# The next tile's q/k/v projection moved to the start of the down phase

### What does this kernel compute?

```python
def reference(x, ln_g, ln_b, w_qkv, w_out, w_gate, w_up, w_down):
    xn = layernorm(x)                                  # 16 x 4096 rows of 1024
    # attention branch
    qk, v = split(layernorm(xn) * ln_g + ln_b) @ w_qkv.T   # 512 + 512 columns, q == k
    q, k = rotate(qk * 64 ** -0.5), rotate(look_around(qk))
    sim  = where(mask, NEG, q @ k.T)                   # 128 x 384 per window and head
    att  = (softmax(sim) @ look_around(v)) @ w_out.T
    # feed-forward branch
    xq   = act_quant(xn)
    h    = silu(xq @ tern(w_gate).T) * (xq @ tern(w_up).T)  # 4096 wide
    ffn  = act_quant(h) @ tern(w_down).T
    return x + att + ffn
```

### What was edited?

The projection of tile t + 1 moves from behind the down products to ahead of them, into banks 2 and 3 of `pF`, which gate/up block 6 used last, with one head's scores behind each half. The shares of down between the values move with it: values of head 0 come behind the second share and not the fifth, those of head 7 behind the ninth and not the twelfth. On VectorE `take_qk` goes between the row maxima of heads 4 and 5, `take_v` between those of heads 5 and 6. A fourth buffer for v keeps the one that is written apart from the three that are read. SyncE and ScalarE keep their order.

```diff
             def project(t, half):
                 if half == 0:
                     e.wait_ge(LdXn, 16 * (t + 1))
                     if t:
-                        e.wait_ge(Vqk, t)
+                        e.wait_ge(Ss, 8 * t - 1)
                 elif t:
-                    e.wait_ge(Vv, t)
+                    e.wait_ge(Vp, 8 * t - 1)
...
-                    mm = e.matmul(out=pS[half][:], lhsT=xn2T[:, k * 128:(k + 1) * 128],
+                    mm = e.matmul(out=bank(2 + half) if t else pS[half][:], lhsT=xn2T[:, k * 128:(k + 1) * 128],
...
 def values(tp, h):
-                if h == 0 and 2 in cs:
+                if h == 0 and tp + 2 < NT:
+                    e.wait_ge(Vqk, tp + 3)
+                    e.wait_ge(Vv, tp + 3)
+                elif h == 0 and 2 in cs:
                     e.wait_ge(Vv, tp + 2)
-                if h == 4 and tp + 1 < NT:
-                    e.wait_ge(Vp, 8 * (tp + 2))
...
+                for half in range(2):
+                    if t + 1 < NT:
+                        project(t + 1, half)
+                    if tp >= 0:
+                        scores(tp, 4 + half)
                 if tp >= 0:
                     for s in range(12):
                         down(tp, shares[s], shares[s + 1])
-                        if s < 4:
-                            scores(tp, s + 4)
-                        if s >= 4:
-                            values(tp, s - 4)
+                        if s < 2:
+                            scores(tp, s + 6)
+                        if 1 <= s <= 8:
+                            values(tp, s - 1)
...
-                if t + 1 < NT:
-                    project(t + 1, 0)
-                    project(t + 1, 1)
                 if tp >= 0:
                     output(tp)
...
 # VectorE
                 if tp >= 0:
-                    for h in range(3, NH):
-                        row_max(tp, h)
+                    row_max(tp, 3)
+                    row_max(tp, 4)
+                if t + 1 < NT:
+                    take_qk(t + 1)
+                if tp >= 0:
+                    row_max(tp, 5)
+                if t + 1 < NT:
+                    take_v(t + 1)
+                if tp >= 0:
+                    row_max(tp, 6)
+                    row_max(tp, 7)
                 if t < NT:
                     chunk_max(t, 7)
...
                     h_scale(t)
                     quantise_h(t, 0)
                 if tp >= 0:
                     weigh(tp, 0)
                 if t < NT:
                     quantise_h(t, 1)
                 if tp >= 0:
                     weigh(tp, 1)
-                if t + 1 < NT:
-                    take_qk(t + 1)
-                    take_v(t + 1)
                 if tp >= 0:
                     add_up(tp)
```

More of the change, by code:

```diff
@@ L152, in build_nc @@
         xqT.append(sb("xqT1", [128, D], BF16))
-        vaug += [sb(f"vaug{i}", [128, 8 * 65], BF16) for i in (1, 2)]
+        vaug += [sb(f"vaug{i}", [128, 8 * 65], BF16) for i in (1, 2, 3)]
         qkraw = sb("qkraw", [128, 1024], BF16)
@@ L446, in scores @@
                     e.wait_ge(Vrot, tp + 2 if 2 in cs else tp + 1)
[L447 to L451, removed]
+                if 8 * tp + h >= 4:
                     e.wait_ge(Sx, 8 * tp + h - 3)
-                elif tp:
-                    e.wait_ge(Sx, 8 * (tp - 1) + h + 5)
                 for c in cs:
@@ L473, in values @@
                                   lhsT=expT[h % 4][:, c * 128:(c + 1) * 128],
-                                  rhs=vaug[(tp + c - 1) % 3][:, h * 65:(h + 1) * 65],
+                                  rhs=vaug[(tp + c - 1) % 4][:, h * 65:(h + 1) * 65],
                                   start=(c == cs[0]), stop=(c == cs[-1]))
@@ L888, in take_qk @@
                 e.wait_ge(Tqk, t + 1)
-                e.tensor_tensor(out=by_head(qk2[:])[:, :, 0:64], in0=by_head(pS[0][:]),
+                e.tensor_tensor(out=by_head(qk2[:])[:, :, 0:64], in0=by_head(bank(2) if t else pS[0][:]),
                                 in1=by_head(bias[:, 0:512]), op=OP.add).then_inc(Vqk, 1)
@@ L893, in take_v @@
                 e.wait_ge(Tv, t + 1)
-                e.tensor_tensor(out=by_head(vaug[t % 3][:])[:, :, 0:64], in0=by_head(pS[1][:]),
+                e.tensor_tensor(out=by_head(vaug[t % 4][:])[:, :, 0:64], in0=by_head(bank(3) if t else pS[1][:]),
                                 in1=by_head(bias[:, 512:1024]), op=OP.add).then_inc(Vv, 1)
@@ L921, in vector_engine @@
             e.wait_ge(Vwq, 16)
-            for i in (1, 2):
+            for i in (1, 2, 3):
                 chained(e.memset(vaug[i][:].rearrange("p (h c) -> p h c", c=65)[:, :, 64:65], 1.0))
```

### Where does the old version spend its time?

The page is one execution under the profiler, slowest core; times in us unless marked ns, Lnnn a source line. Parts: engine busy times, 40 slices in busy tenths (PEclk is TensorE's granted clock), DMA queues, the critical chain, the costliest instruction groups (busy, mean ns, idle before and its releaser), DMA issues.

```text
span 3471.5 us, 54594 instructions; the slowest of 8 cores (3460.8 to 3471.5 us)
## 1 busy us (share of the span) xinstructions
PE 3169.3 (91%) x16878; PEld 1486.5 (43%) x16878; DVE 2370.2 (68%) x4511; ACT 1386.5 (40%) x1857; POOL 31.2 (1%) x36
## 2 busy tenths in 40 slices
PE   2035699999999999999999999999999999999998
PEld 0012344444444444444444444444444444444443
DVE  1645666777667776776677676776677677776674
ACT  3854433343333333343334333343334333333332
POOL 0011000000000000000000000000000000000000
PEclk7567899999999999999999999999999999999999
DMA  9566444344333443344434443343334443434332
GB/s 302 181 202 192 121 87 96 78 95 94 92 86 84 93 91 88 83 96 89 97 75 92 90 92 86 85 93 90 89 82 95 91 97 82 88 92 92 86 79 71
DMA packets 756576, 355.11 MB, mean 102 GB/s; under 512 B 719683, under 2 KB 719812, under 8 KB 754116
## 3 DMA queue, kind: packets, MB, share of 16 engines
q1 hardware_dynamic: 747588, 318.06, 39.1%
q0 software_dynamic: 8704, 33.56, 2.9%
HBM read 142.81 MB, written 33.55 MB: 51 GB/s over the span
## 4 chain that ended last, share of the span: by engine, by line
PE 85%; DMA 7%; DVE 2%; issue 2%; ACT 2%; SPq 2%; DVEq 0%; ACTq 0%; POOLq 0%
PE pF L429 25%; PE pF L439 25%; PE pF L493 22%; PE pS L415 6%; PE pF L501 3%; DMA small<-wdT 3%; PE pS L456 2%; DMA expT<-exp 2%; DMA wide<-wuT 1%; PE pF L472 1%; SPq L312 1%; ACT wide L594 1%; SPq L320 0%; PE pF L392 0%; ACT small L604 0%
## 5 line engine op out<-in xcount | busy, mean ns | idle before, releaser
L429 PE MATMUL pF<-wg,xqT 128*128 128x512 fp8e4 x4096 | 976.8, 382 | 98.9 <-DVE wu L712 58.8
L493 PE MATMUL pF<-wd,hqT 128*128 128x512 fp8e4 x4096 | 979.1, 380 | 37.4 <-DVE wd L721 31.3
L439 PE MATMUL pF<-wu,xqT 128*128 128x512 fp8e4 x4096 | 970.5, 380 | 0.4 <-DVE h_sb L816 0.4
L640 ACT ACTIVATE gsb<-pF,xst 128x512 f32<-128x512 f32 x512 | 351.7, 687 | 837.7 <-PE pF L429 834.2
L429 PEld LDWEIGHTS pF<-wg,xqT 128*128 128x128 bf16 x4096 | 402.2, 98 | 589.7 <-issue 112.6
L816 DVE SCALAR_TENSOR_TENSOR h_sb<-pF,xst,gsb 128x512 f32<-128x512 f32 x512 | 382.7, 747 | 298.5 <-ACT gsb L640 182.4
L439 PEld LDWEIGHTS pF<-wu,xqT 128*128 128x128 bf16 x4096 | 390.9, 98 | 427.0 <-issue 5.2
L493 PEld LDWEIGHTS pF<-wd,hqT 128*128 128x128 bf16 x4096 | 358.9, 98 | 357.1 <-issue 41.5
L575 ACT ACTIVATE exp<-pS,nmax 128x384 bf16<-128x384 f32 (+1 forms) x512 | 278.6, 573 | 262.4 <-DVE nmax L864 164.6
L822 DVE TENSOR_REDUCE hst<-h_sb 128x1 f32<-128x512 f32 x512 | 345.8, 675 | 0.0
L864 DVE TENSOR_REDUCE nmax<-pS 128x1 f32<-128x384 f32 (+1 forms) x512 | 281.3, 550 | 54.1 <-DVE pS L856 0.2
(11 more groups left out here) (96 smaller groups left out, 1883.1 us busy)
## 6 DMA issues: line engine op xcount, KB each, us to landing
xb<-x SPq DMA_DIRECT2D x64, 512.0 KB, 3.9
small<-wdT POOLq DMA_DIRECT2D x32, 1024.0 KB, 6.3
xr<-x SPq DMA_DIRECT2D x64, 512.0 KB, 3.8
y<-xr SPq DMA_DIRECT2D x64, 512.0 KB, 3.4
wide<-wuT SPq DMA_DIRECT2D x7, 2048.0 KB, 17.0
wide<-wgT SPq DMA_DIRECT2D x4, 2048.0 KB, 36.8
expT<-exp SPq DMA_TRANSPOSE x512, 2.3
wide<-wqkvT SPq DMA_DIRECT2D x2, 2048.0 KB, 14.3
```

The lines of the kernel that those rows point to most:

```text
L429: mm = e.matmul(out=bank(2 * n + 2), lhsT=xqT[t % 2][:, k * 128:(k + 1) * 128], rhs=wg_sb[:, k, n * 512:(n + 1) * 512], start=(k == 0), st ...
L439: mm = e.matmul(out=bank(2 * n + 3), lhsT=xqT[t % 2][:, k * 128:(k + 1) * 128], rhs=wu_sb[:, k, n * 512:(n + 1) * 512], start=(k == 0), st ...
L493: e.matmul(out=bank(nb), lhsT=hqT[:, k * 128:(k + 1) * 128], rhs=wd_sb[:, k, nb * 512:(nb + 1) * 512], start=(k == 0), stop=False)
L640: e.activation(out=g_sb[n % 2][:], in_=bank(2 * n + 2), func=AF.Silu, scale=xst[t % 3][:, 25:26]).then_inc(Ss, 1)
```

### What were the times without the change?

| what | value |
|---|---|
| time, median of 3 (lowest, highest) | 3476.0 us (3475.95, 3478.9) |
| the profiled execution: time, span of its slowest core | 3473.29 us, 3471.5 us |
| spans of the 8 cores | 3460.8 to 3471.5 us |
| TensorE (PE) matmuls busy | 3169.3 us, 91% of the span |
| VectorE (DVE) busy | 2370.2 us, 68% |
| ScalarE (ACT) busy | 1386.5 us, 40% |
| PE busy in the stretch 1000 to 2000 us | 997.04 us |
| granted TensorE clock in that stretch | 1.00 |

### What did the forecast say?

The prediction took TensorE to bound the kernel, busy 997 of 1000 us in the steady part. It summed 3476 + 74 (stalls in 62 tiles) - 3 (the end) = 3547 us and forecast 3545 us, range 3510 to 3566 us.

### Did it help?

The kernel now needs 1.4% more time.

The changed kernel is slower: 3549.74 us, the median of 4 executions (3511.3 to 3636.43), against 3477.2 us; over the two executions that are compared (3511.3 and 3540.09 us) the ratio is 1.0139 with a 95% interval of 1.0090 to 1.0187. In all of these executions but the shortest, the cores of one die ran part of the time at a lower granted clock (in the profiled one 0.953 on die 0 against 0.961 on die 1, first fence), so sizes are read here and in the experiments from cores of the other die and from executions without it. By the shortest execution, 3511.3 us, the change costs 34 us or 1.0%; core 4 alone, in the profiled executions, takes 37 us longer.

What follows compares the result with a forecast made beforehand.

Steps and rivals of the forecast that it cites:

- the loss per tile: Steady tiles: TensorE stalls about 1.2 us in each of 62 because head 7's exponentials land later, 74 us.
- TensorE sets the time: Steady part: TensorE is busy 997 of 1000 us; with matmuls unchanged, the change only opens or closes waits on it.
- the last values group stays where it was: TensorE's order in a phase: the last values group still stands behind four scores groups and 64 long matmuls.
- its weights, head 7's transposed exponentials, come 1.2 us later: Two takes ahead of VectorE's first weighing cost about 0.6 us each, so head 7 lands about 1.2 us later.
- The step that failed: VectorE's queue from 1012.36 us to the first weighing: it has no wait that could shrink.
- there is no slack at the last group: Last values group on TensorE: its weight load already started after a 0.22 us idle, so any delay stalls it.
- 62 tiles pay it on top of the time before: Steady part: each of 62 tiles stalls about 1.2 us, adding 74 us to 3476 us.
- the first values group stalls by 0.2 to 0.3 us for the second take: First values on TensorE now wait for the second take, 0.2 to 0.3 us, within the same 1.2 us.
- the end gains 3 us: Kernel end: 16 down matmuls behind the last values cover the 2.95 us wait for the weighed transpose, -3 us.
- The rival: VectorE reaches the first weighing no later, its queue keeping more slack: 3465 us; faster by over 0.2% had chance 0.1.

### Why was the prediction right, and where its sum was wrong?

The forecast was 3545 us (3510 to 3566), slower; measured were 3549.74 us, the median of four executions, against 3477.2. The direction and the mechanism hold; the close number is luck. The sum adds 71 us to the kernel before, and 34 us of the measured 72.5 are the change's own, by the shortest execution (3511.3 us); the rest goes with a lower granted clock of one die in the other three (0.953 against 0.961 in the profiled one), which no term of the sum contains. The mis-sized term is the loss per tile: 1.2 us in the sum, 0.65 us measured over the mean tile of the kernel before.

**The main cause.** SyncE issues the transpose of head 7's exponentials behind that of the first weighed half, and that one waits for VectorE's first weighing. The change puts the two takes of the projection in front of this weighing; the weighing, both transposes and the last values group on TensorE (the matmuls of head 7's values) all come 0.9 to 1.0 us later, and TensorE waits about 0.6 us for that group in nearly every tile (32.8 us in 54 waits between 500 and 3300 us on core 4, against 6.9 us in 12 before). It is shown from both sides. The changed kernel with head 7's transpose issued ahead of the first weighed half's took 3462.5 us, against 3473.9 us for the kernel before beside it (ratio 0.9957, 0.9937 to 0.9977). The kernel before, its projection unmoved, with two idle products of the takes' length where the takes now stand, took 3528 us in its two shortest executions; over the three compared the ratio is 1.0164 (1.0100 to 1.0227).

- **That TensorE sets the time and the change can only open or close waits on it: right.** The matmuls on TensorE are the same. Between 1000 and 2000 us, where core 4 has its full granted clock (1.00) in both kernels, TensorE is busy 988 us where it was 994.
- **That the last values group stays where it was, behind 64 long matmuls and four score groups: right.** With head 7's transpose issued first, and the wait for it gone, the group starts 17.00 us after the start of the last up block, against 16.86 before; the rest, 0.14 us, is the wait of the first values group for the second take.
- **That its weights, head 7's transposed exponentials, come 1.2 us later: the first mis-sized term.** The takes do cost 0.60 us each in VectorE's queue, but the weighing moves by 1.00. The step that failed said that VectorE had no wait there that could shrink. Before, the reciprocal of the weighing starts 1.40 us after the quantisation ahead of it; with the takes in front, 1.20 us. These are the rows of before (core 1, the phase that the prediction read):

```profile
1024.69 1.29 DVE L843 TENSOR_SCALAR h_sb<-h_sb,hst 128x2048 f32<-128x2048 f32 x1
1026.09 0.18 DVE L875 RECIPROCAL rsum<-pF 128x4 f32<-128x4 f32 x1
```

  The weighing needs the values of head 3. In the same phase these are, on TensorE:

```profile
1025.73 0.25 PE L472 MATMUL pF<-vaug,expT 128*128 128x65 bf16 x3
```

  They end at 1025.98, 0.11 us ahead of the reciprocal, and the median distance over 55 tiles of core 4 is 0.11 us too. So 0.20 us of wait was hidden there: no idle time is noted, since the quantisation's record ends just then. With the two idle products in the kernel before, head 3's values stand where they stood (11.75 us after the start of the last up block), and the two starts are 1.20 us apart as well: the wait is used up. The Trainium skill, Perfetto Trace Analysis, "Per-instruction lifecycle", says that a semaphore wait lies outside the window that the profiler shows; this trace agrees, the 0.20 us appear only in the distance between two starts.
- **That there is no slack at the last group: the second mis-sized term.** The idle time of 0.22 us that was read belongs to the weight loads of the last values group, which run ahead of the matmuls; the matmuls have no wait noted in that tile (core 1):

```profile
1030.84 0.26 PE L472 MATMUL pF<-vaug,expT 128*128 128x65 bf16 x3
```

  They start 2.54 us after the start of the issue of head 7's transpose (1028.30); in the waiting tiles of the changed kernel it is 2.42. The difference, 0.12 us, was slack.
- **That 62 tiles pay it on top of the time before: the third.** The kernel before already lost to this wait: its mean tile takes 48.95 us and one without a wait 48.72. The changed kernel's mean is 49.60, and the new wait takes the place of the old one. So per tile 1.20 - 0.20 - 0.12 = 0.88 over a tile without a wait (measured, by the median tile, 49.61 - 48.72 = 0.89), of which 0.23 was being paid already; 62 x 0.65 = 40 us instead of 74.
- **That the first values group stalls by 0.2 to 0.3 us for the second take, within the same loss: right in kind, the stall somewhat smaller.** It stalls by 0.16 us. Taking it away by moving the second take forward left the kernel at 3509.5 us and the tile at 49.60; the last group waited 0.73 instead of 0.57 us.
- **That the end gains 3 us: about 5.** The last but one output no longer waits (2.98 us before on core 4), and from there to the end it takes 31.8 us instead of 33.7. The waits in the kernel before, on core 4:

```profile
3436.17 1.46 PE L501 MATMUL pF<-wout,attnT 128*128 128x512 bf16 x6 [2.98 <-DMA attnT<-attntm]
...
3444.41 2.29 PE L493 MATMUL pF<-wd,hqT 128*128 128x512 fp8e4 x5 [6.33 <-DMA hqT<-hq_b]
...
3464.74 1.94 PE L501 MATMUL pF<-wout,attnT 128*128 128x512 bf16 x6 [2.94 <-DMA attnT<-attntm]
```

  and the changed kernel's end on core 4, from the last but one output:

```profile
3475.04 1.89 PE L497 MATMUL pF<-wout,attnT 128*128 128x512 bf16 x8
...
3479.89 0.27 PE L451 MATMUL pS<-krot,qrot 128*128 128x128 bf16 x2 [2.52 <-ACT exp L573]
3480.63 0.27 PE L451 MATMUL pS<-krot,qrot 128*128 128x128 bf16 x2 [0.47 <-ACT exp L573]
3484.34 2.29 PE L489 MATMUL pF<-wd,hqT 128*128 128x512 fp8e4 x5 [3.44 <-DMA hqT<-hq_b]
...
3498.70 0.22 PE L468 MATMUL pF<-vaug,expT 128*128 128x65 bf16 x2 [1.03 <-DMA expT<-exp]
3498.76 3.62 PE L489 MATMUL pF<-wd,hqT 128*128 128x512 fp8e4 x16
3502.21 1.89 PE L497 MATMUL pF<-wout,attnT 128*128 128x512 bf16 x8
```

  The wait of the last output for the weighed transpose (2.94 us) is gone and the one for the hidden rows is 2.89 us shorter, but the scores and the values have new ones (2.52, 0.47 and 1.03 us in the rows shown).

Together 40 - 5 = 35 us; measured were 34 us by the shortest execution and 37 us on core 4, from which the terms are read.

The rival, that VectorE would reach the first weighing no later and 3465 us would come out, named the right gate: with head 7's transpose freed from the weighing the changed kernel takes 3462.5 us. Of the slack that it supposed in VectorE's queue, 0.20 us of the 1.20 were there.

Left open: why the issue of head 7's transpose took 1.5 to 2.4 us in nine of 55 tiles of the kernel before (core 4), so that it landed late, and more than 1.3 us in none of 54 tiles of the changed one.

### What carries over to other kernels?

Where one queue issues transfers for several consumers, an early wait in it is a wait for all that stand behind: issue first what is ready first and is wanted first. Here exchanging two transposes was worth 0.5% in the kernel before (ratio 0.9946), and with the exchange in both kernels the move of the projection costs 5 us instead of 34; the fastest kernel measured is the one before with the exchange alone, 3457.3 us. When work moves forward on an engine that looks idle enough (VectorE 68% busy), follow what stands behind it in that queue up to the engine that sets the time, and take the loss per tile from many tiles: the mean of the kernel before may already hold part of the price.

### What did the runs show of the hardware?

- The issue of one 128x384 transpose holds SyncE's queue for 1.18 us, half of the 2.33 us until it lands. The Trainium skill, DMA: Bandwidth & Descriptors, "Issuing engines are not separate DMA queues", calls the time of initiating a transfer usually small against the transfer itself; for these transposes the measurement decides: eight of them, issued one behind the other, hold the queue for 11.08 us (seven of 1.18 or 1.19 us, one of 1.79, and the steps between them).
- A 128x512 product on VectorE that reads and writes SBUF took 0.68 us, as long as a take of the same size that reads PSUM (0.68 us); in a full queue either pushes the next instruction back by 0.60 us.
